# Moving the second token group's ranking and normalisation ahead of the second quad's products

### What does this kernel compute?

```python
x = x + xattn(layernorm(x), ctx, ctx, w_q, w_k, w_v, causal)
xn = layernorm(x)                                  # (2048, 128)
shared = silu(xn @ shared_w1.T) @ shared_w2.T      # hidden 512
gates, idx = top_k(xn @ gate_w.T, 2)               # of 8 experts
gates = softmax(gates, axis=1)
selected = sum over the two: gate * (silu(xn @ w1[idx].T) @ w2[idx].T)
x = x + shared + selected
```

### Which lines change?

On PE, `rank(1)` and `count()` move from inside the third quad's first products to right behind `down(0)`. Both transposes of the second group's normalised tokens move from behind `down(1)` to ahead of it. On ACT, the second group's eight normalisations move ahead of the second quad's Silus, and the Tanh for its gates (`gate_turn(1)`) moves from the third quad's Silus into the second quad's. No operation is added or taken away.

```diff
@@ TensorE
             up(0, 2, HC)
             up(1, 0, 2)
             down(0)
+            rank(1)
+            count()
             up(1, 2, HC)
-            down(1)
             transpose_x2n(1, 0)
             transpose_x2n(1, 1)
-            up(2, 0, 2)
-            rank(1)
-            count()
-            up(2, 2, HC)
+            down(1)
+            up(2, 0, HC)
             up(3, 0, 2)
             down(2)
             up(3, 2, HC)
@@ ScalarE
             hidden(0, 0, 2)
             evacuate_x2nT(0, 1)
             hidden(0, 2, HC)
-            hidden(1, 0, HC)
             normalise(1, 0)
             normalise(1, 1)
+            hidden(1, 0, 2)
+            gate_turn(1)
+            hidden(1, 2, HC)
             evacuate_x2nT(1, 0)
             evacuate_x2nT(1, 1)
-            hidden(2, 0, 2)
-            gate_turn(1)
-            hidden(2, 2, HC)
+            hidden(2, 0, HC)
             hidden(3, 0, HC)
```

### What did one profiled run look like?

One profiled execution on the slowest core, in us unless ns is written; L12 is line 12 of the kernel. 1 busy time (PEld: TensorE's weight loads), 2 busy tenths in 40 slices (PEclk: granted clock), 3 DMA queues, 4 the chain that ended last, 5 costly groups with the idle time before them and its releaser, 6 DMA issues.

```text
span 163.1 us, 4140 instructions
## 1 busy us (share of the span) xinstructions
PE 136.0 (83%) x1085; PEld 120.1 (74%) x1086; DVE 87.2 (53%) x397; ACT 54.6 (33%) x101; POOL 81.3 (50%) x107
## 2 busy tenths in 40 slices
PE   6999995898899649869899999999999999994000
PEld 6777995346595149559899999999999999993000
DVE  6368798988203860146445444555554455534433
ACT  3217758652464500203223332222333222230000
POOL 5542214577500777777467555544455554455200
PEclk9999999699999996999999999999999999999755
DMA  5999993021100232412411222221212223119195
GB/s 164 297 402 306 399 412 137 17 66 56 50 0 6 74 110 91 110 50 83 98 39 50 83 60 65 56 79 53 81 52 65 65 65 80 50 49 282 39 298 204
DMA packets 16877, 19.35 MB, mean 119 GB/s; under 512 B 2515, under 2 KB 13782, under 8 KB 16608
## 3 DMA queue, kind: packets, MB, share of 16 engines
q1 hardware_dynamic: 14592, 14.93, 29.2%
q0 software_dynamic: 2272, 4.27, 7.9%
HBM read 12.86 MB, written 6.78 MB: 120 GB/s over the span
## 4 chain that ended last, share of the span: by engine, by line
PE 59%; DVE 17%; DMA 13%; issue 3%; SPq 3%; ACT 1%; DVEq 1%; POOLq 0%
PE wide_ps L707 18%; PE bank L695 18%; PE wide_ps L638 10%; DMA picked<-y_sb,goes_to 5%; DMA acts_sb<-acts 4%; PE bank L625 3%; DVE x L884 3%; DMA acts_sb<-picked 3%; PE bank L689 2%; DMA xg<-routed 2%; DVE stat L853 2%; PE bank L499 2%; PE bank L549 1%; PE wide_ps L513 1%; DVE acc L968 1%
## 5 line engine op out<-in xcount | busy, mean ns | idle before, releaser
L446 POOL DMA_INDIRECT routed<-sent,place x32 | 31.5, 985 | 21.8 <-DVE sent L948 12.7
L825 ACT ACTIVATE hT<-bank 128x512 f32<-128x512 f32 x39 | 23.3, 597 | 56.4 <-PE bank L695 56.0
L707 PE MATMUL wide_ps<-w_sb,hT 128*128 x312 | 41.5, 276 | 0.0
L695 PE MATMUL bank<-xgT,w_blk 128*128 128x128 f32 x312 | 41.3, 276 | 0.1
L707 PEld LDWEIGHTS wide_ps<-w_sb,hT 128*128 128x128 f32 x312 | 38.0, 192 | 0.4 <-issue 0.2
L695 PEld LDWEIGHTS bank<-xgT,w_blk 128*128 128x128 f32 x312 | 38.0, 192 | 0.3 <-DVE goes_to L1055 0.3
L474 POOL DMA_INDIRECT picked<-y_sb,goes_to x24 | 24.0, 1001 | 22.1 <-DVE y_sb L1065 22.1
L638 PEld LDWEIGHTS wide_ps<-w_sb,h_sb 128*128 128x128 f32 x128 | 16.2, 210 | 8.9 <-issue 4.6
L638 PE MATMUL wide_ps<-w_sb,h_sb 128*128 128x128 f32 x128 | 16.9, 296 | 5.7 <-DVE acc L1008 3.8
L1065 DVE TENSOR_SCALAR y_sb<-wide_ps,row_gate 128x128 f32<-128x128 f32 x24 | 8.4, 351 | 22.9 <-PE wide_ps L707 21.1
L468 POOL DMA_INDIRECT picked<-y_early,goes_to x15 | 14.8, 984 | 9.5 <-DVE y_early L1061 6.4
(11 more groups left out here) (146 smaller groups left out, 142.3 us busy)
## 6 DMA issues: line engine op xcount, KB each, us to landing
w_sb<-w_cols SPq DMA_DIRECT2D x2, 2048.0 KB, 15.0
xg<-routed SPq DMA_DIRECT2D x39, 66.0 KB, 1.8
acts_sb<-acts SPq DMA_DIRECT2D x4, 512.0 KB, 6.5
acts_sb<-picked SPq DMA_DIRECT2D x8, 256.0 KB, 4.6
acts_sb<-acts SPq DMA_DIRECT2D x4, 256.0 KB, 7.0
out_rows<-acc SPq DMA_DIRECT2D x4, 256.0 KB, 2.4
routed<-empty_row SPq DMA_DIRECT2D x15, 66.0 KB, 2.2
w_sb<-w_cols SPq DMA_DIRECT2D x2, 256.0 KB, 7.8
```

Source lines behind the costliest of these rows:

```text
L446: G.indirect_dma_start(routed, bass.IndirectOffsetOnAxis(place[:, i, k:k + 1].bitcast(U32), 0), sent[:, i, k, :], None).then_inc(sent_high ...
L695: last = mm(ps_hT[u][:, c * P:(c + 1) * P], w1_blk[:, u, c * P:(c + 1) * P], xgT[:, u, :], start=True, stop=True)
L707: last = mm(ps_yb[u][:, 0:D], hT[:, u, c * P:(c + 1) * P], w2_sb[:, bass.ds(e, 1), c, :].rearrange("p a d -> p (a d)"), start=(c == 0), st ...
L825: A(hT[:, u, :], ps_hT[u][:], ACT.Silu).then_inc(hT_done, 1)
```

### What were the times without the change?

| what | us |
|---|---|
| median of 3 runs | 164.99 (164.71 to 170.03) |
| the profiled execution's own time | 164.91 |
| its span | 163.1 |
| PE busy | 136.0 (83%) |
| DVE busy | 87.2 (53%) |
| POOL busy | 81.3 (50%) |
| ACT busy | 54.6 (33%) |

### Did it help?

Change in run time: -4.4%.

| | before | after |
|---|---|---|
| median, 10 runs each, us | 164.87 (162.32 to 170.18) | 156.72 (155.66 to 160.84) |
| the profiled execution's own time / its span, us | 164.91 / 163.1 | 157.03 / 155.1 |
| PE busy, us | 136.0 | 133.5 |
| DVE / POOL / ACT busy, us | 87.2 / 81.3 / 54.6 | 86.8 / 81.2 / 54.5 |

The ratio of the times is 0.9556, with a 95% interval from 0.95 to 0.9611. Some executions of every kernel are slower than its others, among them the one that the profile before shows (164.91 us); the ratio leaves them out, the medians do not. 4.44% of 164.87 us is 7.3 us.

What follows compares the result with a forecast made beforehand. The prediction took TensorE to bound the kernel from the shared expert to the last block. Savings of 3.84 (hole), 1.60 (clock) and 0.69 us (Silu wait), 6.1 in all, gave 158.9 us, range 157.6 to 160.6.

Steps and rivals of the forecast that it cites:

- Why VectorE came late: Shared expert: VectorE idles 9.67 us until the second group's ranks at 51.60; with ranks early, TensorE is released at about 50.2.
- ScalarE's normalisations cost nothing: Shared expert: the eight normalisations, 3.18 us, go where ScalarE waited 4.5 us for TensorE, adding no time.
- the wait of 0.69 us ahead of the second quad's second products: Shared expert: TensorE's 0.69 us wait for Silu would be covered by the transposes moved there.
- The rival by which they would push the Silus into TensorE's path: Shared expert: normalisations delay Silus 3.18 us, three second products each run 1.60 us slower, giving 166.9 us; chance of slower 0.02.
- The blocks follow rigidly, and do not come to wait for rows: Blocks: TensorE is busy all 62.60 us, so an earlier start moves the end equally; sends end at about 72, from 81.49.
- The sum: Shared expert: 3.84 us of hole, 1.60 of clock and 0.69 of Silu wait, 6.1 us saved in all.
- The clock: Third quad's second products: without the hole they run at full clock, 3.84 us instead of 5.44, saving 1.60 us.
- The time it was subtracted from: Whole kernel: the old kernel's base time, 164.99 us, from which the 6.1 us saving was taken.

### Why the kernel became faster, and why the forecast fell short

**The main cause.** TensorE stood idle for 3.84 us in front of the third quad's second products, waiting for VectorE's add of the first quad's result, and ran those products at a lower granted clock afterwards (5.44 us, in another trace 6.23, where the changed kernel takes 3.73). The change lets VectorE come to that add earlier, and both go. This is shown from both sides. In the changed kernel the shared expert, from the end of the first quad's second products to the first block, takes 6.99 us less. With its add held back by 7.58 us of other VectorE work, and everything else as early as in the changed kernel, 5.39 us of the 6.99 came back and the kernel took 161.37 us instead of 156.72. With the old kernel's hole filled by unused matmuls, the products behind it took 3.81 us at full clock and the kernel 160.79 us, beside 164.0 without them; by the traces 1.63 to 2.43 us of that lie in the shared expert, and the rest is not explained.

**Why VectorE came late: right in part.** The forecast took it from the row that shows VectorE idle for 9.67 us, ended by the ranks. The row tells only which wait ended last. With the ranks alone moved forward the kernel gained nothing (164.94 to 168.85 us over four runs, beside 163.57 to 166.77 of the old kernel): VectorE then stood 9.44 us for the Tanh of the gates, which sat in ScalarE's list behind the third quad's first Silus. In the old kernel that Tanh ran right beside the first step with the ranks (51.60), and so showed as no wait:

```profile
51.67 0.20 ACT L802 ACTIVATE half_turn<-dm 128x8 f32<-128x8 f32 x1
```

With ScalarE's order and the transposes alone moved the hole stayed at 3.84 us. Neither half brings the hole down; the change works because it moves both. The forecast did not name the second wait; that this did not make it wrong is luck, as the diff moves the Tanh too.

**ScalarE's normalisations cost nothing: right.** They run from 36.95 to 40.14, for the most part where ScalarE had stood 4.52 us for TensorE. They push the second quad's first Silu from 36.71 to 40.04, but TensorE's products that need it start at 42.38 and 45.05, with no idle time in front; the wait of 0.69 us ahead of the second quad's second products is gone, as forecast, with the transposes in its place. The rival by which they would push the Silus into TensorE's path did not come about; the one wait for Silu that is left, 0.69 us in front of the last quad's second products, was there before.

**The blocks follow rigidly, and do not come to wait for rows: right.** In the two traces of the changed kernel the blocks take 70.59 and 70.47 us; in the two of the old one 71.18 and 70.32. The last row is sent and marked at 73.16, where the forecast had about 72; one block waited for its rows, for 0.15 us, in the first of the two traces, and none in the second.

**The sum: too small.** This is the step that failed, together with the time that the sum was subtracted from. The sum had 3.84 of hole, 1.60 of clock and 0.69 of a wait for Silu, 6.1 us in all; restarts and a third wait were put at nothing. The stretch from the first quad's second products to the first block fell from 30.81 to 23.82, by 6.99 us, and in a second pair of traces from 31.61 to 23.94, by 7.67. What was mis-sized:

- The clock. 1.60 us was worked out from the one trace of before. Measured against the changed kernel's products, it is 5.44 - 3.73 = 1.71 in that trace, nearly what was forecast, and 6.23 - 3.73 = 2.50 in the second.
- The restarts. Each wait of TensorE that goes takes about 0.16 us of busy time with it, which the row of the wait does not show: in a stream the next product starts before the recorded end of the last one (the second quad's second products of the changed kernel run from 45.05 to 48.87, and the next products start at 48.71). Three waits went, and of the 2.22 us of busy time that went, 2.22 - 1.71 = 0.51 is left for them. With the add held back, one wait came back and brought 23.85 - 21.98 - 1.71 = 0.16 us of busy time beside the clock.
- A third wait, of 0.25 us for the transposed tokens, was not counted.

With these the first pair comes out: 3.84 + 0.69 + 0.25 of idle time, 1.71 of clock and 0.51 of restarts are 7.00 us, against 6.99 measured.

**The time it was subtracted from: high by about 1 us.** 164.99 us was the median of three runs. Of ten runs of the old kernel, the six below 165 us took 162.32 to 164.99, so that the base was the longest of the six; eight others have their median at 164.0, and two single ones took 163.93 and 164.38. The trace that the forecast was read from had the longest blocks of all eight traces of these kernels (71.18 us, the others 70.08 to 70.59) and the second longest tail (19.48, the others 18.19 to 20.32). With the 7.0 us of the first pair, 164.99 gives 158.0; with a base of 164.0 the forecast sum of 6.1 gives 157.9; both together give 157.0, beside 156.72 measured. So about 0.9 of the 2.2 us by which the forecast was high lie in the sum and 1.0 in the base; the rest is no effect of the change that any run here shows.

### What carries over to other kernels?

A row's releaser is the wait that ended last; before an early release is priced, follow the waiting engine's own list to the next thing it will ask for, and see that it comes early too. Where a hole in front of TensorE goes, count the hole, the slower products behind it (here 1.7 to 2.5 us behind 3.84 us of idle time) and about 0.2 us for every restart (0.16 measured for one alone, 0.51 for three). Take the base from many runs, and check the length of stretches that the change does not touch before their difference is put down to it.

### What did the runs show of the hardware that was not expected?

The part ahead of the change took 41.2 to 42.0 us in six traces and 43.5 in two, with the same code. In those two (the ranks early alone, and the changed kernel's second trace), and in one of the six (the old kernel with the hole filled), TensorE stood 2.15 us for the second group's logits ahead of the first quad's second products. In the other traces it came to them later, with 0.48 us or less to wait; in the first trace of the old kernel, for one, the first quad's first products had run at a granted clock of 0.52 from 29.8 to 33.3 us. Behind the 2.15 us it kept its clock in the kernel with the filled hole, and lost it in the two others. The windows of these products: first the kernel with the filled hole, then the changed kernel's second trace.

```profile
37.70:41.40 3.70, 3.67 (x33) 3.70 (x34) 3.22 (x17) 0.00 (x0) 2.79 (x4) 1.00 0.18 55
```

```profile
38.20:43.50 5.30, 5.30 (x34) 5.29 (x35) 3.44 (x18) 3.40 (x9) 4.08 (x5) 0.68 0.16 53
```

The same idle time cost nothing in one execution and about 1.6 us in the other (3.81 and 5.44 us for the same products). The later start, 43.46 us instead of 41.54, is why the changed kernel's second trace is 157.0 us long although its shared expert repeats to 0.12 us.

The tail behind the blocks, with the same code in all kernels, took 18.19 to 20.32 us; most of what differed was the landing of the last scatters, for which VectorE waited 2.63 us in the longest (the changed kernel with the ranks put back) and 0.81 in the shortest (the old kernel with the ranks alone early):

```profile
148.64 0.35 DVE L1065 TENSOR_SCALAR y_sb<-wide_ps,row_gate 128x128 f32<-128x128 f32 x1 [2.63 <-DMA picked<-y_sb,goes_to]
```

```profile
149.65 0.35 DVE L1064 TENSOR_SCALAR y_sb<-wide_ps,row_gate 128x128 f32<-128x128 f32 x1 [0.81 <-DMA picked<-y_sb,goes_to]
```

What sets that landing time was not tried.
